# Normalised tokens kept in SBUF from the front to the projections, and the sums of weight magnitudes shared between VectorE and ScalarE

## The diff under test

The normalised tokens get one tile of all 2048 tokens that lives through the front and the projections; ScalarE writes into it, the Hadamard transform and the projections read from it, and the store to HBM and the reading back are gone. To make room, the buffers of quantised tokens shrink from two chunks to two quarters of a chunk, and `diag` shares the tile of `mx`. Of every three weight tiles VectorE sums two and ScalarE the third, with Abs and a running sum; ScalarE does one after each token tile, one in each half, and one near the end, and VectorE none within the last stage and one in each quantise step.

```diff
-    xnT_h = dt("xnT_h", [128, NE * T], BF16, "Internal")
...
         _lambda(nc, sem, dve, locals())
-        _front(nc, sem, dve, locals())
         with ExitStack() as pa:
-            vg = pa.enter_context(nc.sbuf_tensor("vg", [128, 16, 512], BF16))
-            _project(nc, sem, dve, vg, locals())
+            with ExitStack() as px:
+                xn = px.enter_context(nc.sbuf_tensor("xn", [128, 16, T], BF16, side="right"))
+                _front(nc, sem, dve, xn, locals())
+                vg = pa.enter_context(nc.sbuf_tensor("vg", [128, 16, 512], BF16))
+                _project(nc, sem, dve, xn, vg, locals())
...
-    xst, qst = ([sem(f"h_{n}{i}") for i in range(2)] for n in ("xst", "qst"))
+    qst = [sem(f"h_qst{i}") for i in range(2)]
     wl = [sem(f"w_ld{i}") for i in range(3)]
-    red, col, wmm, rt, wrep = (sem("w_" + n) for n in ("red", "col", "mm", "rt", "rep"))
-    x, xnT_h, xq_h, wupT, wdnT = (g[n] for n in ("x", "xnT_h", "xq_h", "wupT", "wdnT"))
+    redv, reda, col, wmm, rt, wrep = (sem("w_" + n) for n in ("redv", "reda", "col", "mm", "rt", "rep"))
...
-        xnb, xnT = two("xnb", [128, 2048], BF16), two("xnT", [128, 16, 512], BF16)
+        xnb = two("xnb", [128, 2048], BF16)
         W = two("nW", [128, 16, 512])
-        mx, diag, rm1 = sb("nmx", [128, 512]), sb("ndiag", [128, 512]), sb("rm1", [128, 4])
-        qi, qbf = sb("nqi", [128, 16, 512], I8), two("nqbf", [128, 16, 512], BF16)
+        mx, rm1 = sb("nmx", [128, 512]), sb("rm1", [128, 4])
+        diag = mx
+        qi, qbf = sb("nqi", [128, 16, 512], I8), [sb(f"nqbf{i}", [128, 4, 512], BF16) for i in range(2)]
...
+
             @blk.gpsimd
             def _(e):
                 for j in range(64):
                     w, r, c = wtiles[j]
-                    if j >= 3:
-                        e.wait_ge(red, j - 2)
+                    if j >= 3 and j % 3 < 2:
+                        e.wait_ge(redv, 2 * (j // 3 - 1) + j % 3 + 1)
+                    elif j >= 3:
+                        e.wait_ge(reda, j // 3)
                     e.dma_start(out=wst[j % 3][:, :], in_=w[r * 128:(r + 1) * 128,
                                                             c * 2048:(c + 1) * 2048]).then_inc(wl[j % 3], 16)
...
-                def store_xn(c):
-                    for q in range(4):
-                        e.wait_ge(xe, 8 * c + 8)
-                        e.dma_start(out=xnT_h.rearrange("p (f t) -> p f t", f=16)[
-                                        :, 4 * q:4 * q + 4, c * 512:(c + 1) * 512],
-                                    in_=xnT[c % 2][:, 4 * q:4 * q + 4, :]).then_inc(xst[c % 2], 16)
-
                 def store_xq(c):
                     for q in range(4):
                         e.wait_ge(cvd, 4 * c + q + 1)
                         e.dma_start(out=xq_h.rearrange("p (f t) -> p f t", f=16)[
                                         :, 4 * q:4 * q + 4, c * 512:(c + 1) * 512],
-                                    in_=qbf[c % 2][:, 4 * q:4 * q + 4, :]).then_inc(qst[c % 2], 16)
-
-                load(0, 1, 2, 3, 4, 5, 6, 7, 8)
-                store_xn(0)
-                load(9, 10)
-                store_xn(1)
-                load(11, 12, 13)
+                                    in_=qbf[q % 2][:, :, :]).then_inc(qst[q % 2], 16)
+
+                load(*range(14))
                 store_xq(0)
-                load(14)
-                store_xn(2)
-                load(15)
-                store_xq(1)
-                store_xn(3)
-                store_xq(2)
-                store_xq(3)
+                load(14, 15)
+                for c in range(1, 4):
+                    store_xq(c)
                 for i in range(2):
-                    e.wait_ge(xst[i], 128)
                     e.wait_ge(qst[i], 128)
...
-                                op = e.matmul(psH[n % 4][:, :], h[:, :], xnT[c % 2][:, 8 * a + b, :],
+                                op = e.matmul(psH[n % 4][:, :], h[:, :], xn[:, 8 * a + b, c * 512:(c + 1) * 512],
...
+                jobs = iter(range(2, 64, 3))
+
+                def magnitudes():
+                    for j in itertools.islice(jobs, 1):
+                        e.wait_ge(wl[2], 16 * (j // 3 + 1))
+                        e.activation(wst[2][:, :], wst[2][:, :], AF.Abs,
+                                     accum_out=acc[:, j:j + 1]).then_inc(reda, 1)
+
                 def evacuate(t):
-                    c = t // 4
-                    if t % 4 == 0 and c >= 2:
-                        e.wait_ge(mm, 16 * (c - 1))
-                        e.wait_ge(xst[c % 2], 64 * (c // 2))
                     for i in range(2):
                         e.wait_ge(tp, 2 * t + i + 1)
-                        e.copy(out=xnT[c % 2][:, 8 * i:8 * i + 8, (t % 4) * 128:(t % 4 + 1) * 128],
+                        e.copy(out=xn[:, 8 * i:8 * i + 8, t * 128:(t + 1) * 128],
                                in_=psT[i][:, :, :]).then_inc(xe, 1)
...
                         e.activation(xnb[p][:, :], xt[t % 3][:, :], AF.Identity,
                                      bias=negmr[p][:, :], scale=rstd[p][:, :]).then_inc(xnd, 1)
+                        magnitudes()
                         if t % 4:
                             evacuate(t - 1)
                     evacuate(4 * c + 3)
@@ -370,13 +364,15 @@
                     for k in range(8):
                         e.wait_ge(mm, 16 * c + 2 * k + 1)
                         e.copy(out=W[c % 2][:, k, :], in_=psH[2 * k % 4][:, :]).then_inc(ev, 1)
+                    magnitudes()
 
                 def widen(c):
                     e.wait_ge(qd, c + 1)
-                    if c >= 2:
-                        e.wait_ge(qst[c % 2], 64 * (c // 2))
                     for q in range(4):
-                        e.copy(out=qbf[c % 2][:, 4 * q:4 * q + 4, :],
+                        n = 4 * c + q
+                        if n >= 2:
+                            e.wait_ge(qst[q % 2], 16 * (n // 2))
+                        e.copy(out=qbf[q % 2][:, :, :],
                                in_=qi[:, 4 * q:4 * q + 4, :]).then_inc(cvd, 1)
...
                     widen(c)
+                    if c == 2:
+                        magnitudes()
...
-                jobs = iter(range(64))
+                jobs = iter([j for j in range(64) if j % 3 < 2])
 
                 def magnitudes(n):
                     for j in itertools.islice(jobs, n):
                         e.wait_ge(wl[j % 3], 16 * (j // 3 + 1))
                         e.reduce_sum(acc[:, j:j + 1], wst[j % 3][:, :], axis=AX,
-                                     apply_absolute_value=True).then_inc(red, 1)
+                                     apply_absolute_value=True).then_inc(redv, 1)
...
                                                AO.subtract))
                         op = e.tensor_tensor(Wc[:, k, :], Wc[:, k, :], psH[n % 4][:, :], AO.add)
                         op.then_inc(bf, 1)
-                        if k % 2:
-                            magnitudes(1)
                     e.wait_ge(bf, 8 * c + 8)
                     if c:
                         e.wait_ge(mt, c)
...
                         op = e.tensor_scalar(diag[:, i * 128:(i + 1) * 128], g["idf_s"][:, :],
                                              rm1[:, i:i + 1], 127.0, AO.mult, AO.mult)
                     op.then_inc(dgd, 1)
-                    magnitudes(2)
+                    magnitudes(1)
                     e.wait_ge(rep, c + 1)
                     if c:
...
                         last_stage(c + 1)
-                e.wait_ge(red, 64)
+                e.wait_ge(redv, 43)
+                e.wait_ge(reda, 21)
                 for k in range(2):
...
-        xn = sb("xn", [128, 16, T], BF16)
...
@@ -533,12 +529,6 @@
         with nc.Block() as blk:
             @blk.sync
             def _(e):
-                def tokens(c):
-                    for q in range(4):
-                        e.dma_start(out=xn[:, 4 * q:4 * q + 4, c * 512:(c + 1) * 512],
-                                    in_=xnT_h.rearrange("p (f t) -> p f t", f=16)[
-                                        :, 4 * q:4 * q + 4, c * 512:(c + 1) * 512]).then_inc(xl[c], 16)
-
...
-                tokens(0)
                 e.dma_start(out=cosT[:, :], in_=g["cosd"][:, :]).then_inc(tab, 16)
                 e.dma_start(out=sinT[:, :], in_=g["sind"][:, :]).then_inc(tab, 16)
-                for c in range(1, 4):
-                    tokens(c)
                 for j in range(NJ):
...
                     if c == 0:
                         e.wait_ge(ul[u % 4], 64 * (u // 4 + 1))
-                    if u == 0:
-                        e.wait_ge(xl[c], 64)
                     for part, free in enumerate((fa, fb)):
```

More of the change, by code:

```diff
@@ L198, in _, with _front @@
                 e.copy(out=g["neglam"][:, :], in_=p2[:, 0:16]).then_inc(rep, 1)
-def _front(nc, sem, dve, g):
+def _front(nc, sem, dve, xn, g):
     ld = [sem(f"n_ld{i}") for i in range(3)]
@@ L205, in _front @@
```

(12 more changed lines are left out.)

## The computation

```python
xn = _layernorm(x, axis=-1)                      # x: (8, 2048, 2048)
s = _L0_attn_ref(xn, Wq, Wk, Wv, Wo, ...)        # q = xn @ Wq, k = xn @ Wk, v = xn @ Wv, rope, ...
g = _silu(_L0_ffn_ref(xn, w_up, w_down))
x = x + s * g

def hbitlinear(x, w, bits):
    xh = fwht(x)                                 # over the last dim
    xq = act_quant(xh, bits)                     # per token: max of magnitudes, 8 bits
    wq = weight_quant(w)                         # scale = mean(|w|), values -1, 0, 1
    return einsum('bsh,oh->bso', xq, wq)
```

## The kernel as it stood

| | us |
|---|---|
| median of 3 runs | 3593.78 |
| lowest, highest | 3593.73, 3765.1 |
| profiled execution, its own time | 3590.89 |
| span of its slowest core (core 6) | 3589.3 |
| spans of the eight cores | 3568.7 to 3589.3 |

### Its profile

The page is one execution under the profiler, slowest core; times in us unless marked ns, Lnnn a source line. Parts: engine busy times, 40 slices in busy tenths (PEclk is TensorE's granted clock), DMA queues, the critical chain, the costliest instruction groups (busy, mean ns, idle before and its releaser), DMA issues. The chain is left out here.

```text
span 3589.3 us, 46994 instructions; the slowest of 8 cores (3568.7 to 3589.3 us)
## 1 busy us (share of the span) xinstructions
PE 2796.2 (78%) x13664; PEld 1312.7 (37%) x13888; DVE 2069.5 (58%) x2925; ACT 1623.0 (45%) x2988; POOL 625.8 (17%) x892
## 2 busy tenths in 40 slices
PE   1445259999995777677667766799998999999998
PEld 1222124444442333333333333344443444444443
DVE  5788623666664666666666666100269874765740
ACT  2222213222223888888888888111333315124120
POOL 0000100010001233223223322100000130230323
PEclk9767679999997889889899998899999999999999
DMA  8877596888862010010011000341221252352354
GB/s 259 268 251 244 137 229 177 219 209 226 221 196 75 13 36 13 13 32 17 13 24 25 13 13 1 66 85 45 78 79 47 83 193 60 106 173 60 120 159 152
DMA packets 217226, 397.76 MB, mean 111 GB/s; under 512 B 15505, under 2 KB 130706, under 8 KB 203922
## 3 DMA queue, kind: packets, MB, share of 16 engines
q1 hardware_dynamic: 184338, 275.20, 25.6%
q0 software_dynamic: 32640, 119.55, 13.3%
HBM read 346.46 MB, written 79.69 MB: 119 GB/s over the span
## 5 line engine op out<-in xcount | busy, mean ns | idle before, releaser
L605 PE MATMUL psP<-xn,wu 128*128 128x512 bf16 x2509 | 554.3, 381 | 72.3 <-DMA xn<-xnT_h 69.6
L757 PE MATMUL psE<-kg,qh 128*128 128x512 bf16 (+3 forms) x1224 | 366.9, 386 | 298.6 <-ACT eb L823 261.5
L823 ACT ACTIVATE eb<-psE 128x1024 bf16<-128x1024 f32 (+7 forms) x768 | 584.8, 770 | 24.5 <-PE psE L761 17.9
L1145 PE MATMUL psU<-fxq,upw 128*128 128x512 bf16 x2001 | 459.4, 382 | 24.0 <-DMA upw<-wu_h 21.5
L1185 PE MATMUL psD<-dnw,K 128*128 128x512 fp8e4 x2048 | 451.4, 384 | 14.1 <-ACT gb L1252 8.5
L605 PEld LDWEIGHTS psP<-xn,wu 128*128 128x128 bf16 x2560 | 251.0, 98 | 375.0 <-issue 75.5
L886 DVE COPY PT<-psPT 128x1024 bf16<-128x1024 bf16 (+7 forms) x384 | 193.2, 531 | 265.2 <-PE psPT L772 255.4
L834 ACT ACTIVATE P<-eb,R 128x128 bf16<-128x128 bf16 (+15 forms) x256 | 307.2, 1200 | 63.3 <-DVE eb L877 51.0
L1269 DVE TENSOR_TENSOR fW<-fW 128x1024 f32<-128x1024 f32 x32 | 39.2, 1225 | 511.9 <-ACT fW L1207 510.4
L757 PEld LDWEIGHTS psE<-kg,qh 128*128 128x128 bf16 x1280 | 115.6, 104 | 562.2 <-issue 536.3
L1145 PEld LDWEIGHTS psU<-fxq,upw 128*128 128x128 fp8e4 x2048 | 200.7, 98 | 302.9 <-issue 88.7
(11 more groups left out here) (148 smaller groups left out, 3998.2 us busy)
## 6 DMA issues: line engine op xcount, KB each, us to landing
wst<-wupT POOLq DMA_DIRECT2D x32, 1024.0 KB, 10.5
wst<-wdnT POOLq DMA_DIRECT2D x32, 1024.0 KB, 6.6
w<-wupT SPq DMA_DIRECT2D x64, 512.0 KB, 7.0
w<-wdnT SPq DMA_DIRECT2D x64, 512.0 KB, 7.2
upw<-wu_h SPq DMA_DIRECT2D x128, 256.0 KB, 2.7
dnw<-wd_h SPq DMA_DIRECT2D x64, 512.0 KB, 4.3
wu<-wqk POOLq DMA_DIRECT2D x80, 256.0 KB, 8.6
qk_h<-qk POOLq DMA_DIRECT2D x20, 1024.0 KB, 12.0
```

Of the source, the lines that this page charges most:

```text
L605: op = e.matmul(psP[p % 3][part][:, :], wu[u % 4][:, k, part * 128:(part + 1) * 128], xn[:, k, c * 512:(c + 1) * 512], start=(k == 0), sto ...
L757: op = e.matmul(psE[c][:, b4 * 128:(b4 + k) * 128], qp[:, c * T + qt * 128:c * T + (qt + 1) * 128], kp[:, col:col + k * 128], start=True, ...
L823: e.activation(eb[c][t % (4 - c)][:, b * 128:(b + nb) * 128], psE[c][:, 0:nb * 128], AF.Exp, scale=ISQ, accum_out=Za[:, a:a + 1]).then_inc ...
L1145: op = e.matmul(psU[n % 2][:, :], upw[n % 3][:, f, :], xq[:, f, :], start=(f == 0), stop=(f == 15))
```

## Measured

The edit hardly moved the run time (+0.49%).

The changed kernel takes 3614.13 us (median of 7 runs, 3609.23 to 3731.46) against 3595.05 us for the kernel before, measured beside it: ratio 1.0049, 95% interval 1.0038 to 1.0060. It is 0.5% slower. The long times at the top of the ranges are executions in which a die ran at a lower granted clock; ratios and traces here use the others.

A forecast was written before the change was run, and what follows sets the result against it. Memory traffic and VectorE were taken to limit the front in turns, with TensorE idle at the seam. 3594 - 43 (seam) + 10 (front) = 3561 us, 8 times in 10 between 3535 and 3588.

The forecast's parts named there:

- the seam: Between front and projections: with tokens resident TensorE waits only for the first weights, steady work from 453 instead of 496, 43 us gained.
- a front 10 us longer: Front: 18 + 6 + 2 us for extra loads, later statistics phases and halved buffers, less 16 us of sums saved.
- the price of the third weight tile beside each token tile: Statistics phases: three weight tiles beside a token tile instead of two cost 18 us in the first, about 3 in each later.
- seven more tiles less 2 MB of stores: Before the first Hadamard, DMA already full at 305 to 317 GB/s: 7 more tiles of 1.05 MB, fewer stores, cost 18 us.
- The rival: Front statistics: engines wait in one ring of three, each step 13.5 us, 16 steps 216 instead of 161, time 3606; no own chance.
- The saving: Front: VectorE loses 21 sums, 48 us, mostly hidden behind Hadamard matmuls; last of each stage and quantise-step ones save about 16 us.
- halved buffers at the end: End of the front: the halved buffers of quantised tokens cost 2 us.
- TensorE for full from the seam on: Projections: TensorE is full after the seam, so all 43 us gained there lie on the path.
- 5 us allowed for a slow start: Start of the projections: about 5 us for TensorE's slower clock, moving steady work from a start near 448 to 453.
- ScalarE's room: Front: ScalarE has room for 21 summing passes of about 2.1 us.

## Afterwards

### Why the prediction was wrong

The prediction was 3561 us, in a range of 3535 to 3588, as the sum of 43 us gained at the seam and a front 10 us longer. Measured were 3614 us, a ratio of 1.0049: in the mean of the cores 32 us gained between the projections' first load and their last store, and a front 52 us longer.

**The main cause.** The change took 16 of the 64 weight tiles out of the last stages of the front and put them beside the token tiles, where the memory queues were already busy 0.97 (first phase) and 0.89 (chunk 2) of their time. The front grew by 52 us in the mean of the eight cores (first load of the projections at 482.5 instead of 430.6 us), more than the resident tokens gave back (32 us). With both engines summing at the old places and the tokens resident, the kernel took 3559.9 us against 3590.5 for the kernel before, ratio 0.991; with the sums all on VectorE at the old places and the tokens resident, 3562.2 us; with the new division and places alone, tokens through HBM, 3640.9 us. With the bytes of each weight tile cut to an eighth in the changed kernel, VectorE ended the front at 397 instead of 475 us. So it is the bytes, and where in the front they are asked for.

**How the trace shows it.** During the first last stage and maximum the queues moved 246 GB/s over 46 us before and 1 GB/s over 43 us after: the ring holds three weight tiles, and nobody empties it there. In the statistics of chunk 2 they moved 294 GB/s over 39 us before and 321 GB/s over 55 us after. Some 91 MB of weights, tokens and stores go through the front after the change (99.8 MB before, with the stored tokens), and the time in which nothing moves cannot be made up at 310 to 320 GB/s. The Trainium skill's page "HBM Reference", section "Specifications (TRN2)", gives about 358 GB/s for each core of a pair that both stream; no run here reaches that for long: of the stretches of 25 us and more that were read, the fastest moved 332 GB/s (26 us, in the kernel after), with all eight cores at work.

**The step that failed** is the price of the third weight tile beside each token tile. The prediction charged 18 us in the first phase (the statistics of chunks 0 and 1, up to the first last stage) and 3 us in each of the two later ones (the statistics of chunks 2 and 3), 24 in all. Measured on core 6: 36.4 us in the first (86.8 to 123.2) and 15.9 and 14.8 in the others, 67 in all. With 7.7 us saved in the last stages, 6.6 in the quantise steps and a start 2.2 us later that makes VectorE's 55 us. Two things were wrong:

- For the later phases, whose 3 us the prediction gives without a working, I had taken the three tiles loaded ahead as a credit that nearly covers the extra ones. But the kernel before has that credit too, and the four extra tiles of a phase are four more MB in a stretch that already ran at 0.89 of the queues' time. A statistics step of 4.2 MB (three weight tiles, one token tile) at about 310 GB/s is 13.5 us; the chunk took 55 us for four of them.
- In the first phase the prediction counted seven more tiles less 2 MB of stores, 5 MB. From 21 us to the first last stage the queues of core 6 moved 11.7 MB more (38.9 against 27.2), and at the 310 GB/s of that stretch 11.7 MB are 38 us, as much as it grew (87.0 to 125.6 us); they were busy 0.95 of its time. 10.2 MB of it are weights: eight tiles more are asked for, not seven, and all of those loaded ahead have landed when the last stage begins, where about two were still on their way before. Of the 2 MB of stores only about 1 MB went out in this phase before, and two more token tiles land in it now. Part of these bytes moved only while the engines waited for each other at the end of the phase, and no run separates that part. There the trace shows ScalarE standing 8.6 us for its weight tile before it evacuates the last transposed tokens, so that the Hadamard matmuls start late and VectorE waits 11.9 us for them instead of 2.0; with an eighth of the bytes it still waited 7.3 us.

**The rival had the right mechanism, and its number was partly luck.** The prediction named, as the strongest way to the other side, that every statistics step goes at the pace of 4.2 MB, with a front 55 us longer and a time of 3606 us. VectorE ended the front 55 us later on core 6, and the kernel took 3614. But the rival charged 55 us for the statistics alone, where 67 were measured, and left out the 14 us that the last stages and quantise steps gave back; the two errors nearly cancel. The prediction gave it no chance of its own and ended its range at 3588 us, below it, though both rested on the same DMA shares of 0.99 and 1.00. Its explanation, that the engines wait for each other in one ring, does not by itself cause the loss: with the same ring and the same division but the tiles at the old places the loss was gone, and ScalarE stood 16.4 us for its tiles instead of 82.1.

**The saving was right.** The last stages hid most of their sums behind TensorE: they became 7.7 us shorter on core 6 (103.1 to 95.4), for 36 us of sums taken away, while VectorE's wait for the Hadamard matmuls rose from 24.1 to 59.3 us, and the quantise steps became 6.6 us shorter. Together 14 us, 16 forecast. So those sums had been nearly free on VectorE, and they kept the queues busy at the same time; taking them away freed what was not short. The 2 us forecast for the halved buffers at the end were small as expected: from VectorE's end to the first load it is 1.1 us more on core 6, 1.4 in the mean.

**The seam was right in mechanism and too large in size.** TensorE starts 16.7 us after the first load in the mean of the cores, 17 forecast, and the two waits for tokens are gone. The gain was put at 43 us and measured 32. Two parts of that: the estimate came from the slowest core, which waited 38.6 and 21.8 us where the cores' mean was 33.5 and 22.6; and 7.4 us (mean) come back as a new stall at the slots of the values, where ScalarE stands for a tile of the feed-forward weights before it frees PSUM (33.5 + 22.6 - 16.7 - 7.4 = 32 us). The prediction took TensorE for full from the seam on; it was not. Counted from the first load of the projections, in the mean of the cores, the matmuls of the values start 42 us earlier than before, the eleventh load of the feed-forward weights goes out only 34 us earlier, and on core 6 the queues are busy without a pause from 500 to 580 us (shares of 1.01 to 1.05). So these loads did not move forward as far as TensorE. The stall is there as well with the tokens resident and all sums at their old places (6.4 us). A smaller slip: the one slot that TensorE did before its second wait was read as run at half clock, with 5 us allowed for a slow start. The granted clock of that slot was 0.50 for 4.1 us and 1.00 for the other 5.1.

**ScalarE's room was judged rightly.** A pass over a 128x2048 tile took 1.91 us and 0.19 us for reading the sum, 2.1 us forecast. What the prediction did not price is where ScalarE would stand: 82.1 us for its weight tiles, with VectorE standing 32.6 us for square roots behind it, 0.0 before. The Trainium skill's page "ScalarE: Activation LUTs", section "Table sets: the hidden batching unit", says that abs is in every table set; the trace agrees: the front has one table load of 1.3 us at the square roots, before and after.

### What to carry to other kernels

Work that streams data from HBM through a small ring has two costs, the engine's and the queues', and they have to be looked at phase by phase: put it where the queues are idle, even if the engine is not. Before taking such work out of a phase, read in the windows what the queues do there and in the phase that receives it; in this kernel the phases at 0.89 to 0.97 of the queues' time paid 67 us for 16 added tiles, 4.2 us each, where 1.05 MB at 310 GB/s are 3.4 us, and this with room on both engines. A gain at a seam should be checked against the next consumer that waits for a load: here loads moved forward 34 us and TensorE 42.

### What the runs showed of the hardware that was not expected

With the tokens resident and the tiles at their old places, giving a third of the sums to ScalarE took 48 us of work from VectorE and changed nothing measurable (ratios 0.9910 with it and 0.9920 without, intervals overlapping). From 21 us to the first last stage of that kernel VectorE is busy 48.1 of 87 us and the queues are at 0.97 and 321 GB/s, and in the last stages VectorE waits 34.5 us in all for the Hadamard matmuls (24.1 before): the freed time became waiting. Over the whole front VectorE stands 38.5 us for weight tiles (32.4 before), 15.3 us for ScalarE's square roots and 10.8 us for the turned maxima (neither before), beside the 10.4 us more for TensorE.
